# Reordering the opening of a fused LayerNorm, Mamba, expert and attention kernel

**Profiler page.** One profiled execution on the slowest core, in us unless ns is written; L12 is line 12 of the kernel. 1 busy time (PEld: TensorE's weight loads), 2 busy tenths in 40 slices (PEclk: granted clock), 3 DMA queues, 4 the chain that ended last, 5 costly groups with the idle time before them and its releaser, 6 DMA issues. The chain is left out here.

```text
span 664.0 us, 6889 instructions; the slowest of 8 cores (656.9 to 664.0 us)
## 1 busy us (share of the span) xinstructions
PE 606.4 (91%) x2068; PEld 345.5 (52%) x2068; DVE 555.9 (84%) x608; ACT 440.0 (66%) x705; POOL 552.2 (83%) x246
## 2 busy tenths in 40 slices
PE   7949999998998998999898899599899999999997
PEld 4414444444444444444443444244577777668787
DVE  3149999999999999999999999999777868559356
ACT  1265975875895695687586688545557777475386
POOL 1159999999999999999999999989388999723066
PEclk7869998998999999899999899899989999999999
DMA  7073295373326233328424327320130100000000
GB/s 197 4 158 112 67 129 158 111 127 109 111 50 241 80 76 107 132 70 211 113 72 128 114 100 140 116 81 2 63 97 0 47 18 1 1 0 1 1 1 9
DMA packets 30517, 55.72 MB, mean 84 GB/s; under 512 B 4752, under 2 KB 6160, under 8 KB 30480
## 3 DMA queue, kind: packets, MB, share of 16 engines
q1 hardware_dynamic: 29616, 54.01, 30.7%
q10 hardware_dynamic: 864, 1.26, 0.6%
HBM read 54.61 MB, written 0.66 MB: 83 GB/s over the span
## 5 line engine op out<-in xcount | busy, mean ns | idle before, releaser
L1654 POOL TENSOR_TENSOR m_bx<-m_u,m_bb 128x1024 f32<-128x1024 f32 (+1 forms) x104 | 295.4, 2864 | 20.4 <-DVE m_u L1524 17.4
L1438 ACT ACTIVATE m_a_ps<-m_delta,m_aneg 128x512 f32<-128x512 f32 x256 | 172.0, 685 | 93.5 <-DVE m_h L1552 92.6
L1318 PE MATMUL m_y_ps<-m_pd,ident 128*128 128x512 f32 x352 | 170.3, 618 | 9.5 <-DVE m_pd L1563 9.5
L1552 DVE TENSOR_TENSOR_SCAN m_h<-m_a_ps,m_carry,m_bx 128x512 f32<-128x512 f32 x128 | 155.6, 1267 | 0.9 <-issue 0.8
L1552 DVE TENSOR_TENSOR_SCAN m_h<-m_a_ps,m_bx 128x512 f32<-128x512 f32 x128 | 148.3, 1207 | 9.5 <-POOL m_bx L1654 9.0
L567 POOL TENSOR_TENSOR f_gl<-f_g,f_gh 128x1024 fp32r<-128x1024 f32 (+1 forms) x48 | 105.3, 2210 | 19.6 <-ACT f_gh L543 19.2
L1318 PEld LDWEIGHTS m_y_ps<-m_pd,ident 128*128 128x128 f32 x352 | 69.0, 199 | 85.3 <-issue 70.6
L1563 DVE TENSOR_TENSOR m_pd<-m_h,m_c_ps 128x1024 f32<-128x1024 f32 x88 | 106.3, 1208 | 4.7 <-issue 3.2
L1664 POOL TENSOR_TENSOR m_pq<-m_h,m_cc 128x1024 f32<-128x1024 f32 x40 | 93.9, 2354 | 1.5 <-PE m_y_ps L1318 1.5
L1318 PE MATMUL m_y_ps<-m_pq,ident 128*128 128x512 f32 x160 | 76.2, 598 | 5.5 <-POOL m_pq L1664 5.5
L538 ACT ACTIVATE f_g<-f_h_ps,f_bias 128x512 f32<-128x512 f32 (+1 forms) x96 | 54.2, 609 | 33.0 <-PE f_h_ps L429 31.6
(11 more groups left out here) (222 smaller groups left out, 885.2 us busy)
## 6 DMA issues: line engine op xcount, KB each, us to landing
m_bb<-rows SPq DMA_DIRECT2D x128, 256.0 KB, 4.3
m_cc<-rows SPq DMA_DIRECT2D x40, 256.0 KB, 5.0
f_w<-in_ew SPq DMA_DIRECT2D x8, 512.0 KB, 3.6
m_cw<-in_cw SPq DMA_DIRECT2D x3, 512.0 KB, 10.2
m_wp<-in_wp SPq DMA_DIRECT2D x3, 386.5 KB, 9.5
a_w<-in_aw SPq DMA_DIRECT2D x1, 538.0 KB, 3.3
x<-in_x SPq DMA_DIRECT2D x2, 256.0 KB, 5.5
m_cw<-in_cw ACTq DMA_DIRECT2D x1, 512.0 KB, 8.2
```

The lines of the kernel that those rows point to most:

```text
L1318: mm = pe.matmul(y_ps[:, h, :], k.ident[:], p[:, h, :], start=False, stop=(at == STATES), skip_group_check=True)
L1438: act.activation(a_ps[:, i % A_BANKS, :], m.delta[:, kk % CHUNKS, h, :], ACT.Exp, scale=m.aneg[:, h * STATES + n:h * STATES + n + 1]).then ...
L1552: dve.tensor_tensor_scan(m.h[:, g % H_RING, h, :], a_ps[:, (HALVES * g + h) % A_BANKS, :], m.bx[:, g % BX_RING, h, :], 0.0 if first else m ...
L1654: pool.tensor_tensor(m.bx[:, slot:slot + w], u, bb, ALU.mult).then_inc(s.bx, 1)
```

**Starting point.**

| What | us |
|---|---|
| Three timed executions | 667.05, 720.33, 723.74 |
| The profiled execution, time | 665.78 |
| Its slowest core, span | 664.0 |
| Spans of the 8 cores | 656.9 to 664.0 |
| TensorE busy in the span | 606.4 (91%) |
| VectorE busy | 555.9 (84%) |
| GpSimd busy | 552.2 (83%) |
| ScalarE busy | 440.0 (66%) |
| Squares of the first chunk end | 7.69 |
| Root input of the first chunk starts | 11.85 |
| First scan starts | 40.61 |

**Task.**

```python
x = x + mamba(layernorm(x))      # four layers
x = x + experts(layernorm(x))    # 8 experts, top 2
x = x + attention(layernorm(x))
x = x + experts(layernorm(x))

def mamba(x):
    for i in range(4):
        h = rms(x, norm_w[i])
        xi, z = split(h @ W_in[i].T)
        xc = silu(conv_b[i] + causal_conv4(xi, conv_w[i]))
        delta, B, C = split(xc @ W_x[i].T)        # 64, 16, 16 columns
        delta = softplus(delta @ W_dt[i].T + b_dt[i])
        # 16 states: h_t = exp(delta*A) * h_(t-1) + delta*xc*B
        hs = scan(exp(delta * -exp(A_log[i])), delta * xc * B)
        y = sum_over_states(hs * C) + D[i] * xc
        x = x + (y * silu(z)) @ W_out[i].T
    return x
```

**Patch.** TensorE computes mean and variance of the first chunk before the mean of the second; the variance of the second chunk stands behind the spread of the first chunk's root. VectorE centers the second chunk after it has folded the convolution weights. The projections of chunk 0 come in the order z of half 1, B/C/step, z of half 0, time step; three of them write to the banks of the decays, which are still free. The rest of the LayerNorm (two spreads on TensorE, the scaling on VectorE) stands behind the time step and the first product. ScalarE makes the decay weights first, the softplus before the rounded high part of B and C (`high`), and their final value (`bc`) after the first two decays. The amount of arithmetic is unchanged.

```diff
@@ -1214,7 +1214,7 @@
                     s.cc[i % CC_RING], 16)
 
 
-def mamba_tensor(pe, m, s, k, still, bank, y_ps, c_ps, a_ps, rest_of_norm, scaled, early):
+def mamba_tensor(pe, m, s, k, still, bank, y_ps, c_ps, a_ps, rest_of_norm, scaled, early, later_variance):
 
     def project(kk, piece, h=None, part=None):
 
@@ -1248,9 +1248,9 @@
             if part == 1:
                 mm.then_inc(s.xc_ps, 1)
         elif piece == "z":
-            if kk:
+            if kk or h == 0:
                 pe.wait_ge(s.xc, HALVES * kk + 2 - h)
-            pe.matmul(bank[h] if kk else a_ps[:, h, :], m.wp[:, INNER + h * P:INNER + (h + 1) * P],
+            pe.matmul(a_ps[:, A_BANKS - 1, :] if (kk, h) == (0, 1) else bank[h], m.wp[:, INNER + h * P:INNER + (h + 1) * P],
                       m.hn[:, c * T + TAPS - 1:c * T + TAPS - 1 + T], start=True, stop=True).then_inc(s.z_ps, 1)
         elif piece == "bc":
 
@@ -1273,9 +1273,9 @@
             if kk:
                 pe.wait_ge(s.z, HALVES * (kk + 1))
             for i in range(HALVES):
-                if i:
+                if i and kk:
                     pe.wait_ge(s.bc, kk + 1)
-                mm = pe.matmul(bank[i], m.wdt[:, i * P:(i + 1) * P], m.dtr[:], start=True, stop=True)
+                mm = pe.matmul(bank[i] if kk else a_ps[:, i, :], m.wdt[:, i * P:(i + 1) * P], m.dtr[:], start=True, stop=True)
             mm.then_inc(s.d_ps, 1)
 
     def unread(ps, times):
@@ -1332,16 +1332,18 @@
                   m.bc[:, kk % CHUNKS, :], start=True, stop=True).then_inc(s.c_ps, 1)
 
     project(0, "spread")
+    later_variance()
     for h in (1, 0):
         for part in range(2):
             project(0, "conv", h, part)
+    project(0, "z", 1)
+    project(0, "bc")
+    project(0, "z", 0)
+    project(0, "dt")
     rest_of_norm()
-    project(0, "bc")
-    for h in (1, 0):
-        project(0, "z", h)
     project(0, "low")
-    project(0, "dt")
     prime()
+    pe.wait_ge(s.z, HALVES)
     for i in range(C_BANKS):
         spread_c(i)
     spread = C_BANKS - C_WRAP
@@ -1396,13 +1398,16 @@
         elif piece == "z":
             act.wait_ge(s.z_ps, HALVES * kk + 2 - h)
             wait(act, s.gate, kk - 1)
-            act.activation(m.z[:, c, h, :], bank[h] if kk else a_ps[:, h, :], ACT.Silu).then_inc(s.z, 1)
+            act.activation(m.z[:, c, h, :], a_ps[:, A_BANKS - 1, :] if (kk, h) == (0, 1) else bank[h], ACT.Silu).then_inc(s.z, 1)
         elif piece == "parts":
             act.wait_ge(s.bcp_ps, kk + 1)
             act.activation(m.dtr[BC_ROWS:, :], bank[1][BC_ROWS:, :], ACT.Copy).then_inc(s.dtr, 1)
             if kk:
                 act.wait_ge(s.rows, 16 * kk)
             act.activation(m.raw[:], bank[1][0:BC_ROWS, :], ACT.Copy).then_inc(s.raw, 1)
+            if kk:
+                project(kk, "high")
+        elif piece == "high":
             wait(act, s.low, kk)
             act.activation(m.hi[2 * STATES:BC_ROWS, :], bank[1][2 * STATES:BC_ROWS, :], ACT.Copy).then_inc(s.hi, 1)
         elif piece == "bc":
@@ -1414,7 +1419,7 @@
 
             act.wait_ge(s.d_ps, kk + 1)
             wait(act, s.u, kk - 1)
-            act.activation(m.delta[:, c], banks[:], ACT.Softplus).then_inc(s.delta, 1)
+            act.activation(m.delta[:, c], banks[:] if kk else a_ps[:, 0:HALVES, :], ACT.Softplus).then_inc(s.delta, 1)
 
     def decay_weights(j):
 
@@ -1476,11 +1481,12 @@
     act.wait_ge(s.pad, 3)
     act.activation(m.minus[:], k.ident[:], ACT.Copy, scale=-1.0).then_inc(s.sel, 1)
     act.activation(m.bc_sel[:], k.const[:, C_SEL:C_SEL + 2 * STATES], ACT.Copy).then_inc(s.sel, 1)
-    for item in (("xc", 1), ("xc", 0), ("parts",), ("bc",), ("z", 1), ("z", 0), ("softplus",)):
+    decay_weights(0)
+    for item in (("xc", 1), ("xc", 0), ("z", 1), ("parts",), ("z", 0), ("softplus",), ("high",)):
         piece(0, item)
     carried = -CARRY_WRAP
     for kk in range(LAST + 1):
-        if kk % CHUNKS == 0:
+        if kk % CHUNKS == 0 and kk:
             decay_weights(kk // CHUNKS)
         for n in range(STATES):
             g = STATES * kk + n
@@ -1489,6 +1495,8 @@
                     decay(g, 0)
                 elif item == "a1":
                     decay(g, 1)
+                    if g == 0:
+                        piece(0, ("bc",))
                 elif item == "carry":
                     if carried >= 0:
                         carry(carried)
@@ -1565,8 +1573,8 @@
     project(0, "hn")
     first_rms(dve, s, l, m, ln, 1)
     first_roots(dve, l, ln)
+    first_u()
     rest_of_norm()
-    first_u()
     made = -DVE_WRAP
     for kk in range(LAST + 1):
         for n in range(STATES):
@@ -1883,11 +1891,11 @@
             pe.wait_ge(io.warm, 1)
             rouse(2)
             pe.wait_ge(io.norm, 16)
-            for c in range(CHUNKS):
-                pe.wait_ge(io.x[c], 16)
-                ln_mean(pe, l, k, ln, 0, c, x0)
-            for c in range(CHUNKS):
-                ln_variance(pe, l, k, ln, 0, c)
+            pe.wait_ge(io.x[0], 16)
+            ln_mean(pe, l, k, ln, 0, 0, x0)
+            ln_variance(pe, l, k, ln, 0, 0)
+            pe.wait_ge(io.x[1], 16)
+            ln_mean(pe, l, k, ln, 0, 1, x0)
             rouse(1)
             pe.wait_ge(io.ident, 16)
 
@@ -1913,7 +1921,8 @@
 
             pe.wait_ge(s.pad, 4)
             last_output = mamba_tensor(pe, m, s, k, x0[:, T:SEQ], bank, y_ps, c_ps, a_ps, rest_of_norm,
-                                       lambda: pe.wait_ge(l.out, norm_done(0, CHUNKS - 1)), early_norm(0))
+                                       lambda: pe.wait_ge(l.out, norm_done(0, CHUNKS - 1)), early_norm(0),
+                                       lambda: ln_variance(pe, l, k, ln, 0, 1))
 
             pe.wait_ge(s.pd, len(DVE_STEPS))
             pe.wait_ge(s.h, HALVES * STEPS)
@@ -1980,11 +1989,12 @@
             dve.memset(m.dtr[0:BC_ROWS, :], 1.0).then_inc(s.pad, 1)
             dve.memset(m.hi[:].bitcast(F32), 0.0).then_inc(s.pad, 1)
             dve.memset(m.bc[BC_ROWS:, :, :].bitcast(F32), 0.0).then_inc(s.pad, 1)
-            for c in range(CHUNKS):
-                dve.wait_ge(io.x[c], 16)
-                ln_center(dve, l, ln, 0, c, x0, xn)
+            dve.wait_ge(io.x[0], 16)
+            ln_center(dve, l, ln, 0, 0, x0, xn)
             first_rms(dve, s, l, m, ln, 0)
             first_fold(dve, s, m)
+            dve.wait_ge(io.x[1], 16)
+            ln_center(dve, l, ln, 0, 1, x0, xn)
 
             def rest_of_norm():
 
```

**After the run.** The changed kernel takes 663.5 us where the kernel before takes 667.51 us, medians of eight runs each. That is 3.3 us (0.005 x 667.51), 1.8 to 4.8 us by the interval, and clear of noise. The forecast was 664.7 us, 2.3 us less than before.

A forecast was written before the change was run, and what follows sets the result against it. Bound: a serial opening chain, then scans filling VectorE and GpSimd. Gains of 1.4, 0.8 and 0.3 us, with up to 0.9 us lost to the clock, were summed to about 2.3 us: 667.05 to 664.7 us, range 661 to 668.5.

The forecast's parts named there:

- First chunk's variance ahead of the second mean: Opening, TensorE: the first chunk's variance is done at about 9.5 us instead of 11.9, 2.4 us earlier.
- The second variance ahead of the convolution: Opening: 1.8 us of variance before the convolution, partly hidden while scaled tokens are made; costs about 1 us.
- The clock: Convolution: if TensorE's clock rises at the same moment as before, an earlier start loses up to 0.9 us.
- The spreads out of the way: Between convolution and B projection: two spreads of 1.95 us leave, of which 0.8 us were exposed.
- Time step first: After the raw rows: product about 2 us earlier, but GpSimd waits for B's fourth slice; 0.3 us counted.
- The shift arrives nearly whole at the end: Scans after 60 us: VectorE and GpSimd have no slack, so the opening's shift reaches the end nearly whole.
- 1.4 us for the normalization: Start of the convolution: net gain of 1.4 us from the first variance's 2.4 us, after about 1 us of cost.

The follow-up runs named there:

- the run that opened the gap again: The changed kernel with the second chunk's variance behind the convolution instead of ahead of it; ratio 0.9953 to the kernel before.

**Why the prediction was right, and which terms were off.**

The changed kernel is 3.3 us faster (ratio 0.995), and the main cause is the order of the normalization: with the variance order changed alone, the kernel was 2.8 us faster (ratio 0.9958, 1.7 to 3.9 us). With the projection order changed alone it was 0.7 us faster (ratio 0.999, inside noise). The two add up to 3.5 us. This holds for the kernel's time, which is that of the slowest core. In the mean of the eight cores the two orders gained about the same, 1.6 and 1.7 us of 660.7, and both together 2.8 us.

The forecast of 664.7 us was near the measured 663.5. Its range, 661 to 668.5 us, would have held the unchanged kernel too, so the single terms say more than the hit.

- **First chunk's variance ahead of the second mean, forecast 2.4 us earlier.** Right in kind, and sized from the slowest core of one profile, where the input of the root started at 11.85 us. After the change the eight cores start it at 9.13 to 10.06 us, before it they did at 8.80 to 12.71 us; in the mean that is 0.95 us earlier. The new thing is which cores gain. Before, TensorE could not do the first variance until the second half of the tokens had landed, and this differs between cores. Core 6 of the kernel before, in the timeline, where the brackets give the idle time and what ended it:

```profile
9.09 2.08 PE L230 MATMUL ln_ps<-x,mean_w 128*128 128x512 f32 x2 [2.77 <-DMA x<-in_x]
10.96 3.59 PE L203 MATMUL ln_ps<-mean_w,ln_s 128*128 128x1 f32 x16
...
12.71 0.16 DVE L217 TENSOR_SCALAR m_e_first<-ln_ps 128x4 f32<-128x4 f32 x1 [0.74 <-PE ln_ps L203]
```

  The squares of the first chunk had ended at 8.38 us there, but its variance started only at 10.96 us, behind a mean that had waited 2.77 us for tokens the variance does not need. This is how the Trainium skill describes TensorE (page "PSUM — Partial Sum Buffer", section "Engine vs sequencer instructions"): matrix products start and complete in program order. The trace of this core agrees with it: the variance started 2.58 us after its own input was ready (10.96 - 8.38), behind the mean. In the four profiles with the old order the convolution started anywhere from 12.77 to 19.83 us. In the four with the new order it was 13.52 to 16.30 us. The earliest core of a profile started it at 12.8 to 14.0 us with the old order and at 13.5 to 14.5 us with the new one, so it gained nothing; the latest core started it at 18.0 to 19.8 us and at 14.9 to 16.3 us. The spans agree: with the variance order changed alone the fastest core of an execution gained 0.9 us, the mean core 1.6 us and the slowest 2.5 us.
- **The second variance ahead of the convolution, forecast a cost of about 1 us.** It costs 0 to 1 us, by core. In the changed kernel the convolution started up to 1 us after the scaled tokens were ready, 0.6 us in the mean of the cores; in the slowest core of the profile it cost nothing. With this variance moved behind the convolution, the convolution started 0.7 us earlier in the mean (14.40 against 15.10 us), but the way from its end to the raw rows grew by 0.64 us, and the ratio was 0.9953 against 0.995. So its place can't be told by the time, which does not mean that it is free.
- **The clock, forecast to eat up to 0.9 us of the gain.** No such loss was seen: the convolution lasted 8.8 us or more in 6 of 8 cores of the kernel before and 7.1 us in 6 of 8 cores after the change. That is not a gain of the change either, although this pair of profiles looks like one: an unchanged kernel had a long convolution in 6 of 8 cores in one profile and in 2 of 8 in the next. My own later theory, that the variance in the gap kept TensorE from stopping and so raised the clock, fell with the run that opened the gap again and kept 7.1 us in 7 of 8 cores.
- **The spreads out of the way, forecast 0.8 us.** From the end of the convolution to the raw rows it took 4.15 us before and 3.48 after, medians: 0.67 us.
- **Time step first, forecast 2 us at the product and 0.3 us at the end.** The product came 2.3 us sooner after the raw rows (3.44 against 5.73 us). Of this 0.84 us arrived at the first scan (8.57 against 9.41) and 0.74 us at the third input product (13.38 us after the raw rows in the slowest core against 14.12); with the projection order changed alone it was 1.4 us at the first scan. The rest became a wait for the row of B from memory, as forecast; the 0.3 us was too small by half a microsecond to one.
- **The shift arrives nearly whole at the end.** In the mean core the first scan came 2.9 us earlier than in three profiles with both old orders (34.65 against 37.57 us), and the span was 2.8 us shorter (657.90 against 660.72 us). Over the 64 cores of eight profiles a line through span against start of the first scan has slope 1.01, with a correlation of 0.74, so about half of the differences between cores arise later: in the profile of the changed kernel the slowest core started its first scan at 35.04 us, and a core that started it at 37.21 us was 2.3 us faster. VectorE is busy 358.04 of 370 us in the long stage before.

So the sum was 1 us too small. Its terms, 1.4 us for the normalization, 0.8 for the spreads and 0.3 for the time step, are 2.5 us, so that of the 2.3 us no more than 0.2 can have gone to the clock; the clock does not explain the shortfall. The term that was mis-sized is the normalization. At the start of the convolution the mean core gained 1.3 us by it (14.88 us with the variance order changed alone, 16.18 in the four profiles with the old order), as forecast, but the kernel gained 2.8 us, since the latest cores gained most. The time step was the second term too small.

**What to carry to other kernels.**

On an engine with a fixed order, an instruction that waits for a late transfer holds back everything behind it, also what is ready: put first what depends on the first piece alone. In a kernel measured by its slowest core such an order pays in the cores whose transfer is late, so look at all cores and not at one. A change can be worth as much in the mean core and show little in the kernel's time, as the order of the projections did here (1.7 us in the mean core, 0.7 us in the kernel). Before a difference in one pair of profiles is made a cause, profile the unchanged kernel a second time.

**What the runs showed of the hardware.**

The second half of the tokens, issued at 1.2 us, let the second mean start at 6.83 to 9.09 us in the eight cores of one execution of the kernel before. The order of instructions on VectorE can collide with GpSimd: with the B and C parts put ahead of the time step, a VectorE operation on 128x4 elements that started 0.03 us after a GpSimd product of 2.34 us took 2.33 to 2.34 us itself in four of the eight cores. In the other four it started before that product and took 0.16 us.

TensorE's granted clock in the opening also differs between cores. In the kernel before (windows of 8 us of cores 1 and 4; the number before the last two is the granted clock):

```profile
8.00:16.00 8.00, 7.75 (x23) 5.59 (x24) 1.98 (x3) 1.15 (x4) 1.85 (x1) 0.50 0.86 248
16.00:24.00 8.00, 7.16 (x17) 3.60 (x16) 1.28 (x6) 0.31 (x1) 2.62 (x2) 0.64 0.00 1
...
8.00:16.00 8.00, 6.70 (x29) 4.80 (x29) 3.03 (x7) 1.55 (x5) 1.69 (x2) 0.79 0.69 223
16.00:24.00 8.00, 8.00 (x32) 4.44 (x31) 1.01 (x3) 2.66 (x3) 1.94 (x2) 1.00 0.00 0
```

Core 1 runs from 8 to 16 us wholly at the lower level (0.50, 1.2 GHz), with TensorE busy for 7.75 us of it, and its convolution lasts 8.89 us. Core 4 is at the full level (2.4 GHz) from 16 us on, and its convolution lasts 7.14 us. So it is in all 64 cores of the eight profiles: over the first 7.1 us of the convolution the granted clock was 0.57 to 0.80 in the 16 that had it long and 0.90 to 1.00 in the others. The Trainium skill (page "TensorE: Matmul & The Clock Gate", section "What's actually happening") says that the number of slow matrix products at the start differs from run to run of the same kernel. The two profiles of the kernel before agree, with 6 and 2 long convolutions of 8.
